# One table for the order of a decoder layer's steps, in place of a rank for each step

## The chip, the cores and the metric

The kernel runs on one core of one Trainium2 chip. The metric is the device time of one execution in microseconds (us). Three executions of the kernel before took 1594.57, 1595.76 and 1597.27 us; their median is 1595.76 us.

## What is computed

The input `x` is 8 batches of 256 tokens with 256 channels. One decoder layer is computed, cut here to its stages:

```
x = layernorm(x + attention(x))      # q, k, v projections, a short convolution of 4 taps and SiLU each,
                                     # the delta rule in chunks with the inverse of a triangular matrix,
                                     # depthwise convolutions of v with 3, 15 and 31 taps, two products of
                                     # them, softmax weights that mix three branches, an output product
x = layernorm(x + xattention(x, ctx))  # 5 sampled positions per head and query out of 120 context
                                       # rows, interpolated; scores, softmax over the 5, output product
x = layernorm(x + moe(x))            # router, best 2 of 8 experts, two products per expert
```

Everything is float32 at the interface.

## The kernel before

The work is cut into four stages per batch, each written as a generator that yields the name of each of its segments on every engine: F (the q, k, v projections, convolutions and SiLU), A (the delta rule and all that follows it to the first layer norm, `x1`), B (the sampled cross-attention: positions, tables, and for each of the 5 samples `k` and two halves a gather, distances and "hats") and R (the last sample, softmax over samples, output product, second layer norm, router and slots). A fifth, T, exists on DVE alone: the depthwise convolutions with 3, 15 and 31 taps, 98 instructions of the form `acc = v * w + acc` on 128x256 elements, that must all be done before PE's product `mix` in A.

The stages of four batches run together: one step of the pipeline is `run(A=stage_a(i + 1), B=stage_b(i), R=stage_r(i - 1), F=stage_f(i + 2), T=taps(i + 1))`. The step for A's batch 0 has no B and R, that for batch 1 no R, those for batches 2 to 6 have all, that for batch 7 has no F. After it come B of batch 7 with R of batch 6, then R of batch 7, then the eight experts (no part of the order at issue), and the last layer norm. The step is cut below at DVE's copy of `sums` (line 1295), A's first instruction on DVE.

What stands where in a step is set by `order(names)`: every engine walks the same list of (stage, segment) and emits the code of those segments in which it has a part. Engines run their own instructions in order and wait for each other with semaphores, so the list fixes the order of each engine's queue. Before, the list comes from ranks: A's 38 segments are the grid (number 0 to 37), each segment of B, R, F and T has the number of an A segment in `BESIDE`, and within a number the order is A, B, R, F, T. T's piece `n` stands at A's number `n` and has `TAPS_AT[n]` taps.

Names that the text uses: `INVERSE` is A's chain of 4x(128x128) products and transposes from `gram` to `aT`, in which PE, ACT and DVE take turns (DVE evicts `T2T`, `T8T`, `U`, `T32T`, `V`, `TT` and `aT`, line 1311); after it `u0`, `S0`, `u1`, `o1` (PE and ACT; DVE evicts `delta`, line 1338), `mix` (PE's product of `acc` and `kmix`), `ms` (product with `cmix`), the statistics `st` (DVE, line 1345) and `statT`, `hid` (fusion layer), `logit` (DVE's `lg`, line 1349), `fuse`, `gate`, `rms`, `oT` (line 1386), `attn` (line 1392) and `norm` (`x1`, line 1414). PE's products of `masks` with itself in 128x512 form are `stream`: they compute nothing that is kept and stand in front of some products of A. POOL does mask products of the inverse, the products `prod` of each sample with the query, the powers -0.5 and the scatter of rows. `score` is DVE's sum over `prod` (line 1581).

Of the kernel before, what the change touches and what calls it, by code (L numbers as in the profile page):

```python
# [22 lines left out]
P = 128  # L23
B, T, D = 8, 256, 256
NC = T // P
# [10 lines left out]
ROW, META = D + 8, 5  # L36
NTOK = B * P * NC

# [44 lines left out]
)  # L83
for j in range(B):
    PER[f"f_in{j}"], PER[f"out_done{j}"] = 16, 16
# [6 lines left out]
SEGMENTS = dict(  # L92
    A=["sums", "k_tok", "k_chan"] + INVERSE + LATE,
    B=(["x1T", "Qc", "off", "tables", "Qt", "first0", "first1"]
       + [f"{part}{k}{half}" for k in range(NK - 1) for half in range(2)
          for part in ("gather", "dist", "hats")]),
    R=["gather0", "gather1", "turn", "last", "max", "exp", "ctx", "ctxT", "xout", "norm", "x2T", "route",
       "top", "pos", "slots"],
    F=[name + part for name in "kvq" for part in ("", "_conv", "_act")],
)  # L100

TAPS_AT = [3, 3, 3, 5, 3, 4, 4, 4, 4, 3, 4, 4, 5, 2, 4, 9, 4, 4, 4, 6, 2, 4, 0, 3, 4, 4]
SEGMENTS["T"] = list(range(len(TAPS_AT)))
LAST = len(SEGMENTS["A"])

BESIDE = dict(
    A=range(LAST), T=range(len(TAPS_AT)),
    B=[0, 1, 2, 4, 6, 7, 8, 9, 10, 12, 12, 13, 14, 16, 17, 18, 19, 20, 21, 25, 26, 27, 27, 27,
       28, 30, 32, 33, 34, 34, 35],
    R=[2, 3, 4, 4, 6, 6, 6, 8, 9, 10, 11, 12, 13, 15, 17],  # L110
    F=[22, 23, 25, 25, 26, 26, 28, 28, 29],
)


def order(names):

    return [(name, segment) for n in range(LAST) for name in "ABRFT" if name in names
            for at, segment in zip(BESIDE[name], SEGMENTS[name]) if at == n]


def run(**stages):
# [9 lines left out]
def at_least(eng, semaphore, value):  # L131

    if not (isinstance(value, int) and value <= 0):
        eng.wait_ge(semaphore, value)
# [7 lines left out]
def bank_ring(ctx, nc, name, uses, banks):  # L142


    return dict(
        use={u: n for n, u in enumerate(uses)}, uses=len(uses), banks=banks,
        filled=ctx.enter_context(nc.semaphore(f"{name}_filled")),
        read=[ctx.enter_context(nc.semaphore(f"{name}_read{b}")) for b in range(len(banks))],
        per=[len(range(b, len(uses), len(banks))) for b in range(len(banks))])
# [34 lines left out]
def wait_filled(ring, eng, i, use):  # L184
    eng.wait_ge(ring["filled"], i * ring["uses"] + ring["use"][use] + 1)
    return bank_of(ring, use)
# [7 lines left out]
def decoder_layer(nc, x_tok, xT, ctxT, mask, wqkv, wb, convw, msw, kmix, cmix, fw1, fw1s, fb1, fw2,  # L194
# [6 lines left out]
    y_dram = nc.dram_tensor("y_rows", (NTOK + CAP, D), f32).ap()  # L201
    x2_dram = y_dram[0:NTOK, :].rearrange("(b p c) d -> b p c d", b=B, p=P)
    xe_dram = nc.dram_tensor("expert_in", (E * CAP, ROW), f32).ap()

    ctx = ExitStack()
    with ctx:
# [16 lines left out]
        psum = [ctx.enter_context(nc.psum_tensor(f"bank{b}", [P, 512], f32)) for b in range(8)]  # L223
        F = bank_ring(ctx, nc, "F", F_USES, psum[3:4])
        A = bank_ring(ctx, nc, "A", A_USES, psum[0:3])
        R = bank_ring(ctx, nc, "R", R_USES, psum[3:4])
        Bk = bank_ring(ctx, nc, "B", B_USES, psum[4:6])
        G = bank_ring(ctx, nc, "G", G_USES, psum[6:8])
# [217 lines left out]
        def _(sp):  # L446
            def f_load(i):

                at_least(sp, F["filled"], i * F["uses"])
                if not (isinstance(i, int) and i == 0):  # L450
                    wait_filled(A, sp, i - 1, "sums")
                sp.dma_start(xT_sb[:, :, :], xT[i, :, :, :]).then_inc(sem["xT_in"], 16)

            def a_loads(i):

                wait_filled_before(A, sp, i)
                sp.dma_start(xTf_sb[:, :, :], xT[i, :, :, :]).then_inc(sem["xTf_in"], 16)
# [97 lines left out]
        def _(pe):  # L555
# [59 lines left out]
            def per_head(i, use, lhsT, rhs, after=()):  # L615

                bank = take(A, pe, i, use, *after)
                for h in range(H):
# [6 lines left out]
            def stage_f(i):  # L625
                yield "k"
                pe.wait_ge(sem["xT_in"], total("xT_in", i, 16))
                if not (isinstance(i, int) and i < 3):
                    wait_read(R, pe, i - 3, "pos")
                chan_product(F, i, "k_proj", wqkv_sb[:, 1, :, :], xT_sb)  # L630
                yield "v"
                chan_product(F, i, "v_proj", wqkv_sb[:, 2, :, :], xT_sb)
                yield "q"
                chan_product(F, i, "q_proj", wqkv_sb[:, 0, :, :], xT_sb)

# [252 lines left out]
            def stage_r(i):  # L888
# [9 lines left out]
                if not (isinstance(i, int) and i + 2 >= B):  # L898
                    wait_read(F, pe, i + 2, "q_proj")
                turn_tiles(R, i, "ctxT", actx)  # L900
                yield "xout"
                token_product(R, i, "xout", cT, xwT_sb[:, 3, :, :], "ctxT")
                yield "x2T"
                pe.wait_ge(sem["x2"], total("x2", i, 2))
                turn_tiles(R, i, "x2T", x2)
                yield "route"
# [304 lines left out]
        def _(dve):  # L1211
# [59 lines left out]
            def taps(i):  # L1271

                begin(i, ("taps",))
                for n in range(len(TAPS_AT)):
                    yield n
                    for tap, scale, hf in TAP_ORDER[given["taps"]:given["taps"] + TAPS_AT[n]]:
                        w = msw_sb[scale][:, hf, tap:tap + 1]
# [673 lines left out]
```

## Time and profile before

| what | before |
|---|---|
| median of three executions | 1595.76 us |
| the profiled execution | 1600.05 us, its span 1598.2 us |
| one full step (DVE's `sums` to the next), batch 6 | 146.4 us |
| from `sums` to `mix` on PE in it | 98.2 us |
| from `mix` to the next `sums` | 48.2 us |
| busy over the span | PE 80%, DVE 66%, ACT 46%, POOL 25% |

The span holds the pipeline (31 to 1278 us) and then the experts and the last norm. A row of the timeline gives its start, its duration, engine, line, operation, what it writes and reads, how many, and in brackets how long the engine had been idle and what released it.

### The profile page before, as it was taken

The page shows a single profiled execution, that of the slowest core. Times are in us where ns is not written, and L with a number is a line of the kernel's source. Part 1 is how long each engine was busy: PE and PEld are TensorE (multiplying, and loading weights), DVE is VectorE, ACT ScalarE, POOL GpSimd, SP SyncE. Part 2 cuts the span into 40 slices and gives each one's busy share as a digit, 9 for nine tenths or more (in the row PEclk, how much of TensorE's full clock was granted, in tenths as well). Part 3 has the DMA queues.
Part 4 walks back from the last instruction along what each step waited for, and adds up shares of the span by engine and source line. Part 5 has one row for each costly group of instructions (what it writes and reads, how often), then busy time and mean ns, then how long its engine had stood idle before and what let it go on. Part 6 is the DMA issues. An engine that isn't in the chain of part 4 may idle for free. (4 is left out here: it accounts for less than half of the span.)

```text
span 1598.2 us, 25750 instructions
## 1 busy us (share of the span) xinstructions
PE 1284.7 (80%) x9008; PEld 1039.2 (65%) x9008; DVE 1055.2 (66%) x2387; ACT 737.7 (46%) x1185; POOL 397.5 (25%) x303
## 2 busy tenths in 40 slices
PE   4886898688879778887888798788765299999992
PEld 3674776576567557755765675576443189999992
DVE  4976865895689378748856893785343256776764
ACT  1321765476365636554653556366467033333320
POOL 4203103331322241133113222411112112322223
PEclk8998999899899989998999899899777599999996
DMA  7100000000100000000001000000200114444314
GB/s 301 45 1 24 5 1 21 8 22 1 28 8 15 8 22 11 11 22 9 22 1 28 9 15 2 21 9 14 105 11 13 49 22 104 125 138 108 96 21 125
DMA packets 37827, 64.07 MB, mean 40 GB/s; under 512 B 8573, under 2 KB 27494, under 8 KB 34762
## 3 DMA queue, kind: packets, MB, share of 16 engines
q1 hardware_dynamic: 28250, 44.75, 8.5%
q0 software_dynamic: 9456, 17.71, 5.1%
q8 instruction: 75, 1.23, 0.3%
q14 instruction: 46, 0.38, 0.1%
HBM read 39.36 MB, written 22.09 MB: 38 GB/s over the span
## 5 line engine op out<-in xcount | busy, mean ns | idle before, releaser
L1285 DVE SCALAR_TENSOR_TENSOR acc<-vpad,msw,acc 128x256 f32<-128x256 f32 x736 | 326.9, 513 | 5.1
L1000 ACT ACTIVATE nhat<-bank 120x512 f32<-120x512 f32 x320 | 174.0, 601 | 68.6 <-PE bank L557 67.9
L557 PE MATMUL bank<-ixp,sel 97*120 97x256 bf16 x640 | 116.1, 298 | 62.5 <-ACT nhat L1000 49.3
L1107 ACT ACTIVATE nhat<-nhat 120x2048 f32<-120x2048 f32 x80 | 153.5, 1919 | 4.4
L557 PE MATMUL bank<-masks 128*128 128x512 bf16 x496 | 133.8, 409 | 23.0 <-DVE o L1392 15.0
L1000 ACT ACTIVATE W<-bank 128x512 f32<-128x512 f32 x168 | 95.7, 598 | 106.6 <-PE bank L557 61.4
L1783 POOL TENSOR_TENSOR prod<-gs,Qs 128x512 f32<-128x512 f32 x40 | 52.4, 1310 | 369.7 <-ACT gs L1000 248.4
L557 PE MATMUL bank<-w_part,hT_part 128*128 128x256 f32 x1152 | 140.1, 284 | 0.0
L557 PEld LDWEIGHTS bank<-w_part,hT_part 128*128 128x128 f32 x1152 | 138.7, 192 | 0.0
L557 PE MATMUL bank<-xeT_part,w_part 128*128 128x512 f32 (+1 forms) x768 | 137.2, 340 | 1.5 <-DVE xeT_part L1595 1.5
L557 PEld LDWEIGHTS bank<-ixp,sel 97*120 97x120 bf16 x640 | 74.9, 143 | 92.1 <-ACT nhat L1000 71.3
L1833 POOL DMA_INDIRECT y_rows<-ye,yrow_i x48 | 77.3, 1610 | 224.6 <-DVE ye L1645 216.8
L557 PEld LDWEIGHTS bank<-xeT_part,w_part 128*128 128x128 f32 x768 | 119.7, 191 | 18.5 <-issue 1.9
L557 PEld LDWEIGHTS bank<-masks 128*128 128x128 bf16 x496 | 49.7, 103 | 79.7 <-issue 26.8
L1000 ACT ACTIVATE h<-bank,b 128x512 f32<-128x512 f32 (+1 forms) x128 | 72.0, 580 | 55.8 <-PE bank L557 46.3
L557 PE MATMUL bank<-nhat,tab 120*32 120x256 f32 x1280 | 91.8, 408 | 1.2 <-ACT nhat L1107 1.2
L1581 DVE TENSOR_REDUCE sc<-prod 128x32 f32<-128x512 f32 x40 | 27.3, 683 | 82.8 <-POOL prod L1783 82.7
L560 PE MATMUL bank<-masks,gT 128*128 128x128 f32 x320 | 52.6, 299 | 34.0 <-ACT gT L1000 34.0
L1000 ACT ACTIVATE gT<-bank 128x512 f32<-128x512 f32 x80 | 47.2, 592 | 60.8 <-PE bank L557 60.8
L557 PE MATMUL bank<-Tb,W 128*128 128x128 f32 x384 | 53.4, 298 | 24.3 <-DVE Tb L1311 24.3
L557 PEld LDWEIGHTS bank<-Tb,W 128*128 128x128 f32 x384 | 49.9, 209 | 34.1 <-issue 33.6
L1160 ACT ACTIVATE w_part<-w 128x2048 fp32r<-128x2048 f32 x8 | 15.4, 1919 | 116.2 <-PE bank L557 116.2
(257 smaller groups left out, 2540.2 us busy)
## 6 DMA issues: line engine op xcount, KB each, us to landing
w<-in_w SPq DMA_DIRECT2D x16, 1024.0 KB, 9.4
expert_in<-gs POOLq DMA_DIRECT2D x6, 1056.0 KB, 13.1
xe<-expert_in SPq DMA_DIRECT2D x8, 792.0 KB, 6.3
xT<-in_xT SPq DMA_DIRECT2D x8, 256.0 KB, 2.8
xT_fusion<-in_xT SPq DMA_DIRECT2D x8, 256.0 KB, 2.6
x_tok<-in_x_tok SPq DMA_DIRECT2D x8, 256.0 KB, 2.6
y_rows<-x SPq DMA_DIRECT2D x8, 256.0 KB, 3.6
fx<-y_rows SPq DMA_DIRECT2D x8, 256.0 KB, 5.1
```

Source lines behind the costliest of these rows:

```text
L557: return nc.tensor.matmul(o, lhsT, rhs, start=first, stop=last)
L560: return nc.tensor.transpose(o, a, eye if ident is None else ident)
L1000: nc.scalar.activation(dst, view(bank), func, **kw).then_inc(was_read(ring, use), 1)
L1107: act.activation(nhat[half][:, :, :], nhat[half][:, :, :], ACT.Relu, scale=-1.0, bias=1.0).then_inc(sem["nhat"], 1)
L1160: act.activation(w2_p[0][:, :, :], w2_sb[j][:, :, :], ACT.Copy)\
L1285: ins = dve.scalar_tensor_tensor(dst, src, w, dst, ALU.mult, ALU.add)
L1581: count_in(dve.tensor_reduce(sc[:, :, k, :], prod[k % 2][:, :, :, :], AX.X, ALU.add), name)
L1783: pool.tensor_tensor(prod[k % 2][:, :, :, :], gs[:, :, k % 2, :, :], split(Qs[:, :, :], XH), ALU.mult).then_inc(sem["prod"], 1)
L1833: pool.indirect_dma_start(out=y_dram, out_offset=bass.IndirectOffsetOnAxis(ap=yrow_i[j][:, t:t + 1], axis=0), in_=ye[j][:, t, :], in_offse ...
```

## The change

`BESIDE` and the list of 26 unequal pieces of taps go. T is cut into 49 pieces of two taps, and one table `ORDER` of 142 letters names the stage whose next segment follows; each stage's own order stays. Nothing is computed differently, and no instruction or wait is added or removed other than through the order.

```
-TAPS_AT = [3, 3, 3, 5, 3, 4, 4, 4, 4, 3, 4, 4, 5, 2, 4, 9, 4, 4, 4, 6, 2, 4, 0, 3, 4, 4]
+TAPS_AT = [2] * 49
 SEGMENTS["T"] = list(range(len(TAPS_AT)))
-LAST = len(SEGMENTS["A"])
-
-BESIDE = dict(
-    A=range(LAST), T=range(len(TAPS_AT)),
...
+ORDER = (
+    "A B T T B T T A B A R R T A T T R A R B R A T A T R B R A B T A T B T T T A R B T R A "
...
 def order(names):
-    return [(name, segment) for n in range(LAST) for name in "ABRFT" if name in names
-            for at, segment in zip(BESIDE[name], SEGMENTS[name]) if at == n]
+    ahead = {name: iter(SEGMENTS[name]) for name in names}
+    return [(name, next(ahead[name])) for name in ORDER if name in names]
```

In the segments of a full step the new list differs from the old in these places, besides the taps. At the start, B's `off` stands ahead of A's `k_chan`, R's `turn` ahead of `gramT`, and R's `last` and `max` around B's `tables`. In the middle, R's `x2T` stands behind B's `hats00` and `gather01`, and POOL's `slots` behind `V`. B's `dist20` and `hats20` move ahead of `u1` and `o1`. F's `k_conv` to `v_conv` move behind `o1`. B's `gather21` stands ahead of `ms`, `dist21` and `hats21` around `statT`, the whole of `gather30` to `gather31` behind `rms`, `hats31` behind `norm`, and F's `q_act` behind `oT`.

Line numbers of the kernel after are 3 lower. DVE's queue from the end of the inverse to the statistics, before:

```order
L1311 TENSOR_TENSOR Ta<-bank,Tb 128x512 x2
L1285 SCALAR_TENSOR_TENSOR acc<-vpad,msw,acc 128x256 x4
L1311 TENSOR_TENSOR Tn<-bank,masks 128x512 x2
L1246 TENSOR_SCALAR y<-pre,convw 128x256 x2
L1249 SCALAR_TENSOR_TENSOR y<-pre,convw,y 128x256 x6
L1285 SCALAR_TENSOR_TENSOR acc<-vpad,msw,acc 128x256 x3
L1338 TENSOR_TENSOR delta<-bank,rinv 128x256
L1285 SCALAR_TENSOR_TENSOR acc<-vpad,msw,acc 128x256 x4
L1581 TENSOR_REDUCE sc<-prod 128x2x16
L1256 SCALAR_TENSOR_TENSOR qk<-th,y 128x512
L1285 SCALAR_TENSOR_TENSOR acc<-vpad,msw,acc 128x256 x3
L1338 TENSOR_TENSOR delta<-bank,rinv 128x256
```

The same place after:

```order
L1308 TENSOR_TENSOR Ta<-bank,Tb 128x512 x2
L1308 TENSOR_TENSOR Tn<-bank,masks 128x512 x2
L1282 SCALAR_TENSOR_TENSOR acc<-vpad,msw,acc 128x256 x18
L1578 TENSOR_REDUCE sc<-prod 128x2x16
L1335 TENSOR_TENSOR delta<-bank,rinv 128x256 x2
L1243 TENSOR_SCALAR y<-pre,convw 128x256 x2
L1246 SCALAR_TENSOR_TENSOR y<-pre,convw,y 128x256 x6
L1253 SCALAR_TENSOR_TENSOR qk<-th,y 128x512
L1243 TENSOR_SCALAR y<-pre,convw 128x256 x2
L1246 SCALAR_TENSOR_TENSOR y<-pre,convw,y 128x256 x6
L1342 TENSOR_REDUCE st<-W_0 128x2x4
```

The last 18 taps stand in one block, and k's convolution (8 instructions), its SiLU, a `score` and both `delta` now stand behind the last tap.

PE's queue from `mix` (`acc,kmix`) to the statistics' transposes, before (`ixp,sel` are B's distances, `nhat,tab` a gather, `masks,gT` a gather's transposes, `xT,wqkv` a projection of F, `cmix` is `ms`):

```order
L557 MATMUL bank<-acc,kmix 128x256 x6
L557 MATMUL bank<-ixp,sel 120x256 x4
L557 MATMUL bank<-nhat,tab 32x256 x8
L557 MATMUL bank<-ixp,sel 120x256 x4
L560 MATMUL bank<-masks,gT 128x128 x4
L557 MATMUL bank<-cmix,W_0 128x256 x4
L560 MATMUL bank<-masks,gT 128x128 x4
L557 MATMUL bank<-ixp,sel 120x256 x4
L557 MATMUL bank<-xT,wqkv 128x256 x4
L557 MATMUL bank<-masks 128x512 x6
L560 MATMUL bank<-masks,st 12x128 x2
```

and after:

```order
L554 MATMUL bank<-acc,kmix 128x256 x6
L554 MATMUL bank<-xT,wqkv 128x256 x4
L554 MATMUL bank<-nhat,tab 32x256 x8
L554 MATMUL bank<-cmix,W_0 128x256 x4
L554 MATMUL bank<-xT,wqkv 128x256 x4
L554 MATMUL bank<-ixp,sel 120x256 x4
L557 MATMUL bank<-masks,gT 128x128 x4
L554 MATMUL bank<-masks 128x512 x6
L557 MATMUL bank<-masks,st 12x128 x2
```

Between `mix` and `ms` stand now v's projection and a gather, and no longer two groups of distances and the transposes that wait for ACT.

DVE's queue at the end of a step, before:

```order
L1386 TENSOR_TENSOR W_1<-W_1,rrms 128x512
L1581 TENSOR_REDUCE sc<-prod 128x2x16
L1392 TENSOR_TENSOR o<-bank,x_tok 128x512
L1403 BN_STATS bns<-o 128x6 x2
L1407 BN_AGGR mv<-bns 128x2 x2
L1409 TENSOR_SCALAR ve<-mv 128x2
L1414 TENSOR_SCALAR x<-o,mv,rstd 128x256 x2
```

and after:

```order
L1383 TENSOR_TENSOR W_1<-W_1,rrms 128x512
L1253 SCALAR_TENSOR_TENSOR qk<-th,y 128x512
L1389 TENSOR_TENSOR o<-bank,x_tok 128x512
L1400 BN_STATS bns<-o 128x6 x2
L1404 BN_AGGR mv<-bns 128x2 x2
L1406 TENSOR_SCALAR ve<-mv 128x2
L1411 TENSOR_SCALAR x<-o,mv,rstd 128x256 x2
L1578 TENSOR_REDUCE sc<-prod 128x2x16
```

The `score` of the fourth sample has gone from ahead of `attn`'s eviction to behind the norm, and q's SiLU has come in its place.

## Rows read from the trace of the kernel before

**Rows 1.** The page's first part: busy time, share of the span, instructions.

```profile
PE 1284.7 (80%) x9008; PEld 1039.2 (65%) x9008; DVE 1055.2 (66%) x2387; ACT 737.7 (46%) x1185; POOL 397.5 (25%) x303
```

**Rows 2.** DVE's first instruction of four steps, and the end of batch 7's.

```profile
31.01 0.18 DVE L1295 COPY sums<-bank 128x24 f32<-128x24 f32 x1 [6.62 <-PE bank L557]
...
141.63 0.18 DVE L1295 COPY sums<-bank 128x24 f32<-128x24 f32 x1 [0.17 <-PE bank L557]
...
270.18 0.18 DVE L1295 COPY sums<-bank 128x24 f32<-128x24 f32 x1 [0.90 <-PE bank L557]
...
858.80 0.18 DVE L1295 COPY sums<-bank 128x24 f32<-128x24 f32 x1 [2.34 <-PE bank L560]
...
1005.21 0.18 DVE L1295 COPY sums<-bank 128x24 f32<-128x24 f32 x1 [2.41 <-PE bank L557]
...
1144.73 0.74 DVE L1414 TENSOR_SCALAR x<-o,mv,rstd 128x256 f32<-128x256 f32 x2 [0.91 <-POOL rstd L1719]
```

**Rows 3.** Windows of batch 6's step: busy us (instructions), granted PE clock, DMA.

```profile
855.00:1002.00 147.00, 121.78 (x873) 94.14 (x873) 104.72 (x252) 79.27 (x128) 38.09 (x29) 0.92 0.05 14
...
888.00:891.00 3.00, 0.00 (x0) 0.00 (x0) 2.43 (x7) 1.57 (x4) 0.00 (x0) 0.50 0.00 0
```

**Rows 4.** DVE's waits in that step: us in total, times, longest.

```profile
DVE st L1345 <- ACT W L1000: 7.9, 1, 7.9
DVE sc L1581 <- POOL prod L1783: 7.7, 2, 4.9
...
DVE kn L1304 <- POOL rinv L1719: 2.1, 1, 2.1
```

**Rows 5.** DVE's timeline in that step, up to the last tap.

```profile
873.10 3.72 DVE L1285 SCALAR_TENSOR_TENSOR acc<-vpad,msw,acc 128x256 f32<-128x256 f32 x5
...
932.67 7.21 DVE L1285 SCALAR_TENSOR_TENSOR acc<-vpad,msw,acc 128x256 f32<-128x256 f32 x18
...
947.71 0.62 DVE L1246 TENSOR_SCALAR y<-pre,convw 128x256 f32<-128x256 f32 x2 [1.00 <-ACT pre L1000]
...
954.91 2.06 DVE L1285 SCALAR_TENSOR_TENSOR acc<-vpad,msw,acc 128x256 f32<-128x256 f32 x3
```

**Rows 6.** The timeline of POOL beside those taps, and two products of the inverse on PE.

```profile
872.67 2.69 POOL L1750 TENSOR_TENSOR Tb<-W,masks 128x512 f32<-128x512 f32 x2 [8.66 <-DVE W L1311]
...
892.24 3.62 PE L557 MATMUL bank<-Ta,W 128*128 128x128 f32 x16
...
901.20 2.02 PE L557 MATMUL bank<-Tb,W 128*128 128x128 f32 x16 [1.65 <-DVE Tb L1311]
```

**Rows 7.** The timeline of that step from `u0` to `attn`.

```profile
946.88 1.00 PE L557 MATMUL bank<-vb,Ta 128*128 128x64 f32 x8
...
957.03 2.86 PE L557 MATMUL bank<-acc,kmix 128*128 128x256 f32 x12 [0.21 <-DVE acc L1285]
...
965.42 3.49 PE L557 MATMUL bank<-cmix,W 128*128 128x256 f32 x8
...
969.58 0.69 DVE L1345 TENSOR_REDUCE st<-W 128x8 f32<-128x512 f32 x1 [7.91 <-ACT W L1000]
...
974.25 1.03 PE L557 MATMUL bank<-xT_fusion,fw 128*128 128x256 f32 x4
...
983.38 0.18 DVE L1349 TENSOR_TENSOR lg<-bank,fb 128x24 f32<-128x24 f32 x1 [4.51 <-PE bank L557]
...
992.94 0.69 DVE L1386 TENSOR_TENSOR W<-W,rrms 128x512 f32<-128x512 f32 x1 [1.85 <-POOL rrms L1719]
...
995.70 1.89 PE L557 MATMUL bank<-wo,W 128*128 128x256 f32 x8
...
999.13 0.68 DVE L1392 TENSOR_TENSOR o<-bank,x_tok 128x512 f32<-128x512 f32 x1
```

**Rows 8.** DVE's longest wait in the step of batch 7, same columns as rows 4.

```profile
DVE st L1345 <- ACT W L1000: 11.5, 1, 11.5
```

**Rows 9.** PE's timeline in the run of B (batch 7) with R (batch 6).

```profile
1184.28 1.12 PE L560 MATMUL bank<-masks,x 128*128 128x128 f32 x4 [3.23 <-DVE x L1414]
```

More of the change, by code:

```diff
@@ L100 @@
 )
-TAPS_AT = [3, 3, 3, 5, 3, 4, 4, 4, 4, 3, 4, 4, 5, 2, 4, 9, 4, 4, 4, 6, 2, 4, 0, 3, 4, 4]
+TAPS_AT = [2] * 49
 SEGMENTS["T"] = list(range(len(TAPS_AT)))
-LAST = len(SEGMENTS["A"])
-BESIDE = dict(
-    A=range(LAST), T=range(len(TAPS_AT)),
[L108 to L112, printed above, removed]
+ORDER = (
[4 rows of a table added]
+).split()
 def order(names):
-    return [(name, segment) for n in range(LAST) for name in "ABRFT" if name in names
-            for at, segment in zip(BESIDE[name], SEGMENTS[name]) if at == n]
+    ahead = {name: iter(SEGMENTS[name]) for name in names}
+    return [(name, next(ahead[name])) for name in ORDER if name in names]
 def run(**stages):
```

3 rows, old and new, of the table ORDER are left out of this document.

## The prediction, written before the changed kernel had run

> **What bounds the kernel now.** I read the page's first part first: no engine is full; PE is busy 80% of the span and DVE 66% [rows 1], so time lies in waits between engines. Then I cut the span at DVE's `sums` [rows 2]. The step of batch 0 takes 141.63 - 31.01 = 110.6 us, that of batch 1 128.6, the five full ones 1005.21 - 270.18 = 735.0, or 147.0 each, and batch 7's 139.5 to the first instruction of its norm. Together that is 1113.7 of 1598.2 us, and nearly all that the table orders.
>
> In the full step of batch 6 DVE is busy 104.7 of 147 us, PE 121.8, ACT 79.3 [rows 3]. It has two halves. From `sums` to `mix` on PE it is 957.03 - 858.80 = 98.2 us [rows 2, 7]. There DVE sets the pace: the last tap ends at 956.97 [rows 5], and PE starts `mix` 0.06 us later, released by `acc` [rows 7]. From `mix` to the next `sums` it is 1005.21 - 957.03 = 48.2 us, a chain through PE, ACT, DVE and POOL on which DVE mostly waits: 7.9 us for `ms` alone, 4.5 for `logit` [rows 4, 7]. So an instruction that leaves DVE's queue ahead of the last tap shortens the first half if it can stand in a wait of the second; and one of B's steps that leaves PE's or ACT's queue between two links of the chain shortens the second.
>
> **The first half, term by term.** (a) *Work moved behind the last tap.* K's convolution (8 instructions), its wait of 1.0, its SiLU, one `score` and a `delta` leave. Eight at the pitch of a tap, 7.21 / 18 = 0.40 [rows 5], are 3.2 us; with the wait [rows 5], and about 0.6 us of own time for the SiLU and for the `score`, that is -5.4 us. It is covered later by the 7.9 us wait [rows 4]; without that cover it would come back whole.
> (b) *Waits that get filled.* DVE waits 2.1 us for POOL's power ahead of `kn`; the new list has 5 taps more and four small operations of B there. It waits 7.7 - 4.9 = 2.8 us for R's last `prod` [rows 4]; the new list puts `turn` ahead of `gramT` on PE, ACT and POOL, so that `prod` runs before POOL's four mask products. Other waits of this half (for `sce`, `xout`, `route`) are each about 1 us or less. Of these I take -5.5.
> (c) *A new wait at `mix`.* The last 18 taps are one block, 7.2 us, behind `aT`. PE's steps from `u0` on need `TT`; before, they ran from 946.88 to shortly before 957.03 [rows 7], about 9.5 us, with a gather and a projection between, and the new list leaves as much there. So PE reaches `mix` about 2 us after the last tap: +2.0. K's convolution starts as late.
> (d) *Contention and clock.* Two pieces of taps (T7, T8) now stand beside POOL's mask products. Five taps beside two such products took 3.72 us [rows 5, 6] where 5 x 0.40 = 2.0 would do. Lower end 0, if they miss POOL; upper end 2 x 1.7, if all four products meet them. I take +1.0. In the same stretch PE waits more for DVE: a product of 16 ran in 3.62 us at the low clock and in 2.02 at the high one [rows 6], and the granted clock was 0.50 after PE had been idle [rows 3]. Lower end 0, upper end one evicted pair, 1.6; I take +0.5.
> The sum is -7.4, so about 90.8 us.
>
> **The second half.** (e) `mix` to `st` took 969.58 - 957.03 = 12.5 us [rows 7]. PE's `cmix` could start only at 965.42, because two groups of B's distances and transposes, paced by ACT, stood ahead of it. Now only a projection and a gather do, about 2.7 us, so `ms` is read out at about 7.7; but DVE has k's convolution, its SiLU and v's convolution to do first, 3.2 + 0.6 + 3.2 with a `delta` and ACT's turns between, about 8.8. So DVE is late next: -3.7.
> (f) `st` to `hid` took 4.7 us [rows 7]. The distances, transposes and both streams of six now follow here: +0.9.
> (g) `hid` to `oT` (974.25 to 992.94, 18.7 us [rows 7]) stays: ACT gets one weights step more ahead of the first gelu, and two groups of B's fewer behind it. 0.
> (h) `oT` to `attn`'s eviction was 999.13 - 992.94 = 6.2 us [rows 7]. The `score` in front waited for POOL until 998.5, though PE's product, 995.70 + 1.89, was done at 997.6 [rows 7]: -1.5. Q's SiLU in its place hides behind PE. The `score` comes back after the norm, where DVE waits 2.3 us for `sums` anyway [rows 2].
> (i) B's distances behind `attn` delay `sums` by about 0.2; and the filler ahead of `oT` now runs early, PE then idles some 4 us while DVE and POOL do `rms`, and `oT` and `attn` may run at the low clock. Against 1.89 us for `attn` now [rows 7] that is at most +2.7 (the bound: double of `oT`, filler and `attn`); below it is 0. I take +1.0 with the 0.2: +1.2.
> The sum is -3.1, and a full step loses 7.4 + 3.1 = 10.5, to 136.5 us. Five give -52.5.
>
> **The other steps.** Batch 1 has no R, hence not the 2.8 us wait, and its second half is like the full one: -8. Batch 0 has neither B nor R, so nothing is in the chain's way; only k's convolution moves, partly into the wait of (c): -3. Batch 7 has no F: nothing of (a), but also no convolution that holds up `st`, where DVE waited 11.5 us [rows 8]; with only a gather between `mix` and `ms` about 5.5 of them go, on top of (b), (c), (d), (f), (h) and (i), -1.4 together, and of B's work that leaves the stretch to `logit`, for which I take -4: -11. In the run of B with R, PE stood 3.2 us in front of `x2T` [rows 9] with B's distances behind it; now they go first: -3. The rest, from R of batch 7 on, stays.
>
> The sum is -52.5 - 8 - 3 - 11 - 3 = -77.5 us. The profiled execution took 1600.05 with its span of 1598.2, and the median of the runs is 4.3 lower; from the median, 1595.8 - 77.5 = 1518 us.
>
> **Rivals.** *The chain of the inverse is not as ready as DVE would need it* (chance 0.2). Between `T8T` and `U` DVE now has 22 taps, 18 of them in one block, and 20 ahead of `V`. Where PE and ACT are late, DVE waits with the taps still to come, and (b) comes back as new waits; PE has only 25 of 147 us to spare [rows 3]. With (b) at half, (d) at its top, and (e) at two thirds (PE and ACT late in B's work), a full step gains 10.5 - 2.7 - 2.0 (d) - 1.2 = 4.6 us, the kernel with the other steps in proportion 34: 1562 us. For it: PE's high load. Against it: PE's idle stretches are where DVE was late.
>
> *More waits vanish, and the clock holds* (0.12). (c) at 1, (d) and (i) at 0, (b) 1 us more: a full step gains 10.5 + 1.0 + 1.5 + 1.2 + 1.0 = 15.2 us, and the sum is 1595.8 - 76 - 29 = 1491.
>
> *The shared read path* (0.1). Taps read two operands from SBUF, as POOL's mask products do; five of them lost 1.7 us beside 2.69 us of POOL [rows 5, 6]. If each operation of POOL holds a tap up for its whole length, four mask products and a `prod` of about 1.3 us each can take 5.4 more of DVE instead of my 1.0; the step gains 6.1, all seven give about -47: 1549.
> The Trainium skill has a rule for this: by "SBUF — State Buffer", section "SBUF: two separate sides", the port pair that DVE and GpSimd share is an exclusive lock, held for a whole instruction, and a DVE operation with two SBUF inputs takes part in it. By that rule the blocks of taps beside POOL's work are the wrong place, and the sum would be that of this rival; the trace agrees that they slow each other, and shows a loss of 1.7, less than POOL's 2.69 us.
>
> *Slower than before* (0.04). PE falls to its low clock in the chain of the inverse, since it now waits in front of DVE's blocks of taps: each product of 16 costs 1.6 us more [rows 6], and there are ten from `T8T` to `aT`. Seven of them at the low clock (11 us in a step) use up the gain; all ten make a step 5.5 us slower, the kernel about 1625. Against it: the mean granted clock over the step was 0.92, and the 0.50 stood where PE had nothing to do [rows 3]; the new list gives it less such time.
>
> *It does nothing measurable* (0.03): the two halves trade, as when `mix` waits for PE by all that DVE gains; 1596.
>
> **How the numbers follow.** 0.51 stays for the forecast, 1518, its own range 1500 to 1540. I leave out the far case of a slower kernel, the case of no change, and most of the worse part of the first rival: 1494 to 1556 holds about 0.8. A measurement of this kernel tells 0.2%, about 3 us. Faster by more: 0.93; within: 0.03; slower: 0.04.
>
> **What would show it.** In a full step of the new trace: `sums` to `sums` near 136.5 us; `mix` about 91 after `sums` and released by PE's own `o1`, not by `acc`; `st` 9 us after `mix`; no wait of DVE for `prod` ahead of `attn`; `kn` without its 2 us wait. The forecast is wrong if DVE shows waits of more than 2 us at `U` or `V`, if the granted clock is low between `T8T` and `aT`, or if `mix` stays 98 us behind `sums`.

## The result, and the profile after

| what | before | after | forecast |
|---|---|---|---|
| median | 1595.6 us (4 runs) | 1522.9 us (4 runs, 1520.99 to 1523.00) | 1518 (1494 to 1556) |
| ratio | | 0.9541, 95% interval 0.9524 to 0.9557 | 0.951 |
| profiled execution, its span | 1600.05, 1598.2 | 1522.89, 1521.0 | |

The kernel is 4.6% faster, and the forecast held. The profiled execution of before lay 4.5 us above its median and that of after on its median, so the spans differ by 77.2 us and the medians by 72.7. The steps below add up to the 77.2.

Two things that the text needs. `on` is DVE's product with `rrms` (line 1383), the input of `oT`. And the steps of batches 3, 4 and 5 are one piece of code in a loop of the program; `sums` of batches 4, 5 and 6 are the first instructions behind the loop's back edge or its end ("behind the back edge" below), those of the other batches are not.

The page's first part after:

```profile
PE 1255.5 (83%) x8954; PEld 1030.8 (68%) x9008; DVE 1087.3 (71%) x2387; ACT 741.8 (49%) x1185; POOL 389.0 (26%) x303
```

Against [rows 1] DVE is busy 32 us more with the same 2387 instructions, since more of them run beside POOL (`on` takes 7.5 us more in all, the norm of `x1` 5.9, the taps 3.9); PE is busy 29 us less (54 of its records are missing, and the granted clock over a full step rose from 0.92 to 0.96). What went is mostly idle time.

DVE's `sums` of six steps, and the end of batch 7's (those of before: [rows 2]):

```profile
30.65 0.18 DVE L1292 COPY sums<-bank 128x24 f32<-128x24 f32 x1 [6.26 <-PE bank L554]
...
136.86 0.18 DVE L1292 COPY sums<-bank 128x24 f32<-128x24 f32 x1 [0.16 <-PE bank L554]
...
261.12 0.17 DVE L1292 COPY sums<-bank 128x24 f32<-128x24 f32 x1
394.12 0.17 DVE L1292 COPY sums<-bank 128x24 f32<-128x24 f32 x1
529.34 0.18 DVE L1292 COPY sums<-bank 128x24 f32<-128x24 f32 x1 [2.02 <-issue]
...
802.57 0.18 DVE L1292 COPY sums<-bank 128x24 f32<-128x24 f32 x1 [2.09 <-issue]
937.07 0.17 DVE L1292 COPY sums<-bank 128x24 f32<-128x24 f32 x1
...
1064.68 1.58 DVE L1411 TENSOR_SCALAR x<-o,mv,rstd 128x256 f32<-128x256 f32 x2 [0.92 <-POOL rstd L1716]
```

| stretch | before | after | measured | forecast |
|---|---|---|---|---|
| step of batch 0 | 110.6 | 106.2 | -4.4 | -3 |
| step of batch 1 | 128.6 | 124.3 | -4.3 | -8 |
| five full steps | 735.0 | 676.0 | -59.0 | -52.5 |
| batch 7, to the norm | 139.5 | 127.6 | -11.9 | -11 |
| B of batch 7 with R of batch 6, to R's last norm | 106.4 | 108.3 | +1.9 | -3 |
| all that follows (and -0.4 at the start) | 347.1 | 348.0 | +0.5 | 0 |

The five full steps lost 14.6, 11.4, 11.6, 9.6 and 11.9 us. In the step of batch 6 the last tap ended 89.2 us after `sums` (98.2 before), `mix` started at 90.8 (98.2), `st` at 99.6 (110.8), `hid` at 104.4 (115.5), `lg` at 112.8 (124.6), `on` at 122.0 (134.1), `attn`'s eviction at 129.4 (140.3). DVE's waits in that step, after (against [rows 4]):

```profile
DVE lg L1346 <- PE bank L554: 7.8, 1, 7.8
DVE o L1389 <- PE bank L554: 3.0, 1, 3.0
DVE qk L1253 <- ACT th L1022: 2.7, 2, 2.0
DVE sums L1292 <- issue: 2.1, 1, 2.1
...
DVE kn L1301 <- PE bank L557: 0.7, 1, 0.7
```

The 7.9 us for `st` and the 7.7 for `prod` are gone, and the wait ahead of `kn` fell from 2.1 to 0.7. In their place stand 3.3 us more for `lg`, 3.0 for `attn`'s product (`o`) and 2.1 us of "issue" (idle time for which the profile shows no releaser) in front of `sums`. The timeline around `mix` (against [rows 5, 7]; the first row is the last 15 of the 18 taps):

```profile
885.70 6.02 DVE L1282 SCALAR_TENSOR_TENSOR acc<-vpad,msw,acc 128x256 f32<-128x256 f32 x15
...
892.95 0.39 PE L554 MATMUL bank<-u,Tn 128*128 128x64 f32 x2
...
893.39 2.81 PE L554 MATMUL bank<-acc,kmix 128*128 128x256 f32 x12
...
894.46 2.46 DVE L1246 SCALAR_TENSOR_TENSOR y<-pre,convw,y 128x256 f32<-128x256 f32 x6
...
898.86 1.35 PE L554 MATMUL bank<-cmix,W 128*128 128x256 f32 x5
...
902.14 0.67 DVE L1342 TENSOR_REDUCE st<-W 128x8 f32<-128x512 f32 x1
```

`acc` was ready at 891.72; PE reached `mix` 1.67 us later, straight from `o1`'s products and with no wait in brackets. `st` starts without a wait too: DVE comes from v's convolution.

### The profile page after: what moved, and what is told of

Same layout as the page of the kernel before. It is cut to its first block, busy times and chain, and to the rows that moved or that the text cites. A ratio compares the mean times of both kernels' runs of the same rounds, so it can differ in the third digit from the quotient of the medians.

```text
span 1521.0 us, 25692 instructions
## 1 busy us (share of the span) xinstructions
PE 1255.5 (83%) x8954; PEld 1030.8 (68%) x9008; DVE 1087.3 (71%) x2387; ACT 741.8 (49%) x1185; POOL 389.0 (26%) x303
## 4 chain that ended last, share of the span: by engine, by line
PE 44%; DVE 34%; issue 12%; ACT 5%; POOL 3%; DMA 1%; DVEq 1%; SPq 0%; POOLq 0%; ACTq 0%
PE bank L554 40%; DVE acc L1282 12%; PE bank L557 4%; DVE Tb L1308 2%; DVE Ta L1308 2%; DVE actx L1493 2%; ACT nhat L1104 2%; ACT nhat L997 1%; DVE Ta L1322 1%; DVE XT L1320 1%; DVE x L1411 1%; DVE gs L1486 1%; DVE o L1369 1%; POOL o L1765 1%; DVE loc L1444 1%
## 5 line engine op out<-in xcount | busy, mean ns | idle before, releaser
L1282 DVE SCALAR_TENSOR_TENSOR acc<-vpad,msw,acc 128x256 f32<-128x256 f32 x736 | 330.8, 518 | 5.6
L554 PE MATMUL bank<-ixp,sel 97*120 97x256 bf16 x640 | 110.3, 290 | 28.8 <-ACT nhat L997 22.6
L554 PE MATMUL bank<-masks 128*128 128x512 bf16 x442 | 117.2, 398 | 12.9 <-issue 9.1
L554 PE MATMUL bank<-nhat,tab 120*32 120x256 f32 x1280 | 88.3, 399 | 1.8 <-ACT nhat L1104 1.8
L557 PE MATMUL bank<-masks,W 128*128 128x128 f32 x288 | 52.3, 316 | 41.4 <-DVE W L1383 36.9
L557 PEld LDWEIGHTS bank<-masks,W 128*128 128x128 f32 x288 | 36.5, 160 | 56.7 <-DVE W L1383 40.9
L1584 DVE TENSOR_TENSOR hT_part<-h,hT_part 128x768 fp32r<-128x768 f32 x64 | 61.3, 959 | 2.2
L1636 DVE TENSOR_TENSOR ye<-bank,b 128x512 f32<-128x512 f32 x24 | 16.6, 691 | 61.3 <-PE bank L554 60.7
L1722 POOL TENSOR_TENSOR th<-qk 128x512 f32<-128x512 f32 x16 | 16.8, 1050 | 167.1 <-DVE qk L1253 167.1
```

The lines of the kernel that those rows point to most:

```text
L554: return nc.tensor.matmul(o, lhsT, rhs, start=first, stop=last)
L557: return nc.tensor.transpose(o, a, eye if ident is None else ident)
L1282: ins = dve.scalar_tensor_tensor(dst, src, w, dst, ALU.mult, ALU.add)
L1584: dve.tensor_tensor(parts[1], x, parts[0].bitcast(f32), ALU.subtract)\
L1636: dve.tensor_tensor(ye[j][:, 2 * n:2 * n + 2, :], bank[:, :].rearrange("p (t d) -> p t d", t=2), b2_sb[j][:, :].unsqueeze(1).broadcast_to( ...
L1722: pool.tensor_tensor(sq[:, t, :, :], qk[:, t, :, :], qk[:, t, :, :], ALU.mult)\
```

## Experiments

All edits but two are moves in the list of a full step, shown by stage and segment; the letters of `ORDER` follow from it. A `T` is a piece of two taps, `T(6)` stands for six taps. Each run was timed beside runs of the kernel before on its chip; the ratio is to those, and "after" (0.9541) is the one to compare with. "Step" is that of batch 5: 146.3 us before, 136.7 after.

**1. The old second half.**

```diff
-Amix Fk_act Fv Fv_conv Bgather21 Ams Fv_act Fq Fq_conv Bdist21 AstatT Bhats21 Ahid Alogit Afuse Agate Arms
-Bgather30 Bdist30 Bhats30 Bgather31 AoT Fq_act Bdist31 Aattn Anorm Bhats31
+Amix Fk_act Fv Fv_conv Fv_act Bgather21 Bdist21 Ams Bhats21 Fq Fq_conv AstatT Fq_act Ahid Bgather30 Alogit
+Afuse Bdist30 Agate Bhats30 Arms Bgather31 Bdist31 AoT Bhats31 Aattn Anorm
```

> The order after, but from mix on as before: B's gather21 and dist21 ahead of ms, hats21 ahead of k's projection for q, gather30 to dist31 spread over logit, fuse, gate and rms, hats31 ahead of attn, q's SiLU behind statT. Theory (the two halves of a step add up, and in the changed kernel the second half gave 4.4 of the 11.8 us of a full step): mix to st goes back from 8.8 towards 12.5 us, the front keeps its 91 us; 4.4 us in each of five full steps and 3 to 4 in those of batches 1 and 7, so about 1552 us. Rival (the work only trades places; what the front gained could be had with either tail because DVE's wait for ms soaks it up): less than 10 us, 1523 to 1533.

1550.6 us, 0.9721 (0.9703 to 0.9738); step 139.8. `mix` came at 89.4, as in the changed kernel's step of batch 3, and `st` 14.6 to 15.4 us after it instead of 8.7, waiting for ACT's `W`. First DVE's waits in batch 6's step, then two rows of its timeline between `mix` and `ms`:

```profile
DVE sc L1578 <- POOL prod L1780: 4.9, 1, 4.9
...
DVE st L1342 <- ACT W L997: 4.4, 1, 4.4
```

```profile
928.97 0.63 ACT L1022 ACTIVATE th<-y 128x512 f32<-128x512 f32 x1 [3.68 <-DVE y L1246]
...
930.23 1.09 PE L557 MATMUL bank<-masks,gT 128*128 128x128 f32 x4 [4.00 <-ACT gT L997]
```

The theory held in the main: undoing the second half costs 28 of the 73 us. But the halves don't simply add up. `mix` to the next `sums` took 50.4 us, 2.3 more than before. The last two rows show where they go: v's SiLU stands on ACT ahead of the eviction `gT`, and it waits until DVE is through both convolutions, of which before only v's stood there. PE waits for `gT` ahead of `ms`.

**2. K's projection, convolution and SiLU back ahead of the last taps,** with a `delta` and a `score`. The taps are cut into pieces of one here.

```diff
-AaT T(6) Au0 T(12) Bgather20 AS0 Bdist20 Au1 Fk Bhats20 Ao1 Fk_conv Amix Fk_act
+AaT Fk T(7) Au0 Fk_conv T(3) AS0 T(4) Bgather20 Au1 Bdist20 Fk_act T(4) Bhats20 Ao1 Amix
```

> The order after, but k's projection, convolution and SiLU, one delta and one score ahead of the last taps, as before (taps behind aT in pieces of 7, 3, 4 and 4). Theory (what left DVE's queue ahead of the last tap is what the first half gained): the last tap ends 5.4 us later, the 1.6 us by which mix came behind it go, so mix comes 3.8 us later; st comes about 1 us sooner after mix, since DVE has one convolution less there. +2.8 us in each of seven steps with F: about 1542 us. Rival (the gain came from PE's order and from the waits that were filled, not from this move): the last tap moves, but mix hardly does, under 1 us a step, at most 1530 us.

1559.8 us, 0.9769 (0.9753 to 0.9785); step 141.6. The last tap ended 5.0 us later (94.2), `mix` started 3.5 later: as the theory had it. But `mix` to `st` got longer, 9.9 us instead of 8.7, where 1 us less was expected:

```profile
785.32 2.46 DVE L1283 SCALAR_TENSOR_TENSOR acc<-vpad,msw,acc 128x256 f32<-128x256 f32 x4
...
787.83 4.54 PE L555 MATMUL bank<-acc,kmix 128*128 128x256 f32 x12 [2.24 <-DVE acc L1283]
...
794.77 0.62 DVE L1244 TENSOR_SCALAR y<-pre,convw 128x256 f32<-128x256 f32 x2 [6.66 <-ACT pre L998]
```

PE stood 2.24 us in front of `mix` and then took 4.54 us for its 12 products instead of 2.81, at a granted clock of 0.57 in 788 to 792. With the convolution behind the last tap PE doesn't stand there, so the move gave the 3.5 us and 1.7 more in the product. Undoing it costs 37 us, more than undoing any other part.

**3. R's `turn` back behind `gramT`.**

```diff
-Agram T T Rturn AgramT Rlast
+Agram T T AgramT Rturn Rlast
```

> The changed kernel, with R's turn back behind gramT on PE, ACT and POOL, as before. Theory (turn ahead of gramT is what took away DVE's wait for R's last prod): prod comes behind POOL's four mask products, DVE waits up to 2.8 us for it; the four taps behind gram's eviction get 0.7 us shorter without prod beside them: +2 us in five steps, 1533 us. Rival (the other order fills that wait or it is lost again to POOL beside DVE): within 3 us of 1523.

1536.4 us, 0.9622 (0.9601 to 0.9642); step 139.9. `T2T`'s eviction went from 36.1 to 38.0 us after `sums`, and the wait was there again:

```profile
DVE sc L1578 <- POOL prod L1780: 3.7, 1, 3.7
```

POOL's `prod` alone, and DVE's four taps beside two mask products but no longer beside `prod`, 4.33 us in the changed kernel:

```profile
839.33 1.26 POOL L1780 TENSOR_TENSOR prod<-gs,Qs 128x512 f32<-128x512 f32 x1
```

```profile
828.89 3.34 DVE L1282 SCALAR_TENSOR_TENSOR acc<-vpad,msw,acc 128x256 f32<-128x256 f32 x4
```

The theory held for the wait. `mix` came 2.0 us later: 3.7 us of wait, less the 1.0 that the four taps and 0.5 that the subtraction of the scores' maximum no longer lose beside POOL. The kernel lost 13.5 us where the theory said 10, because in these steps `on` to `attn`'s eviction also grew, from 7.4 to 8.7 us; why is not shown.

**4. One group of distances back ahead of `ms`.**

```diff
-Bgather21 Ams Fv_act Fq Fq_conv Bdist21
+Bgather21 Bdist21 Ams Fv_act Fq Fq_conv
```

> The order after, but one group of B's distances (dist21) back between the gather and ms. Theory (PE's order between mix and ms is what cut mix to st): ms is read out about 2.5 us later, at 10 us after mix instead of 7.7, DVE is no longer the late one, st comes 1.5 to 2.5 us later; about +2 us in seven steps, 1537 us. Rival (DVE's two convolutions alone set st): the delay stays within DVE's 8.8 us, no change.

1526.3 us, 0.9567 (0.9551 to 0.9583), not to be told from after. `st` now waited for `ms`, but 0.6 us and no more:

```profile
905.51 0.69 DVE L1342 TENSOR_REDUCE st<-W 128x8 f32<-128x512 f32 x1 [0.55 <-ACT W L997]
```

The rival was the nearer one: one group fits beside DVE's two convolutions, and PE had `ms` ready 0.6 us before DVE came for it (902.14 against 901.5, when ACT had evicted it). PE's queue from `mix` to `ms` is the same here as in run 1, which held `st` up by 5.9 us. The difference is ACT's queue: here v's SiLU stands behind `ms`, and PE waited 0.23 us for `gT` instead of 4.00.

**5. `dist31` ahead of `oT`.** In the changed kernel the end of the step had become longer. Its rows:

```profile
919.58 2.54 PE L554 MATMUL bank<-masks 128*128 128x512 bf16 x11 [0.16 <-issue]
...
924.53 1.25 POOL L1791 TENSOR_TENSOR x_bo<-x,xb 128x512 f32<-128x512 f32 x1
924.58 1.76 DVE L1383 TENSOR_TENSOR W<-W,rrms 128x512 f32<-128x512 f32 x1 [1.06 <-POOL rrms L1716]
...
926.39 0.66 PE L557 MATMUL bank<-masks,W 128*128 128x128 f32 x4 [4.27 <-DVE W L1383]
...
929.51 2.46 PE L554 MATMUL bank<-wo,W 128*128 128x256 f32 x8
```

The filler ran early, PE idled 4.27 us, and from `oT` to the end of `attn` it took 931.97 - 926.39 = 5.6 us; 3.9 before. Edit:

```diff
-AoT Fq_act Bdist31 Aattn
+Bdist31 AoT Fq_act Aattn
```

> The order after, but B's dist31 ahead of oT instead of behind it. In the changed kernel PE ran the filler ahead of oT early, idled 4.3 us, and then worked 5.6 us from oT to the end of attn at a granted clock of 0.56 to 0.87, where it had taken 3.9 before. Theory (idle PE, low clock, and dist31 in the way): with 0.7 us of distances and their transposes ahead of oT and the filler later, oT to attn takes 3.5 to 4 us: -2 us in seven steps, 1509 us. Rival (PE waits for ACT's eviction in the new place and oT comes late, or the clock is low all the same): 0 to +1 us a step, 1523 to 1530.

1500.4 us, 0.9397 (0.9379 to 0.9415); step 133.0, so faster than after by 22 us. The same place, and the windows over it in both kernels (us, busy us with counts of PE, PEld, DVE, ACT and POOL, granted clock, DMA); first the run:

```profile
909.91 0.66 PE L557 MATMUL bank<-masks,W 128*128 128x128 f32 x4 [1.48 <-DVE W L1383]
...
911.25 1.99 PE L554 MATMUL bank<-wo,W 128*128 128x256 f32 x8
...
908.00:914.00 6.00, 4.48 (x25) 3.05 (x23) 3.14 (x3) 1.66 (x4) 2.34 (x3) 1.00 0.00 0
```

then the changed kernel:

```profile
925.00:931.00 6.00, 4.61 (x20) 3.68 (x21) 2.03 (x2) 2.57 (x5) 1.82 (x2) 0.72 0.00 0
```

`oT` to the end of `attn` took 3.3 us at a granted clock of 1.00. `on` to `attn`'s eviction went from 7.4 to 5.2 us, and a further 1.3 us came at the start of the steps behind the loop's back edge, where PE starts `gram` 8.2 us after `sums` instead of 9.5.

**6. 30 filler products ahead of `oT`.**

```diff
-                stream(A, i, "oT", 12)
+                stream(A, i, "oT", 30)
```

> The changed kernel, with 30 filler products ahead of oT instead of 12 (B's dist31 stays behind oT). It adds about 18 x 0.22 = 4 us of PE work that is kept nowhere, in the 4.3 us in which PE idled. Theory (PE's idle time ahead of oT makes the clock low for oT, distances, transposes and attn): oT to attn runs at the high clock, about 1.5 us shorter, and the start of the next step 1 us shorter: -2.5 us in seven steps, 1505 us. Rival (the position of dist31 made the gain, and the clock falls all the same, or the filler ends after on and holds oT up): 1520 to 1530 us.

1513.4 us, 0.9478 (0.9458 to 0.9497). `on` to `attn`'s eviction went from 7.4 to 5.8 us with `dist31` where it was, at a granted clock of 1.00 (646 to 652, the same stretch of batch 4's step): most of run 5's gain there is the clock, not the place of the distances. But the steps in the loop hardly got shorter (136.5 to 137.0), since PE now stalled at their end:

```profile
517.56 0.59 PE L554 MATMUL bank<-masks 128*128 128x512 bf16 x2 [1.99 <-issue]
520.60 0.59 PE L554 MATMUL bank<-masks 128*128 128x512 bf16 x1 [2.45 <-issue]
520.98 3.41 PE L554 MATMUL bank<-headsel,th 128*128 128x128 f32 x16
```

`attn`'s eviction to `sums` took 10.0 to 10.6 us there, with a granted clock of 0.58 in 520 to 524, and 5.1 outside the loop. About half the expected gain was lost to that. What the engine does in these 1.99 and 2.45 us the profile does not show.

**7. Run 5, with `gather30` ahead of `rms`.**

```diff
-Agate Arms Bgather30
+Agate Bgather30 Arms
```

> The order of the run with dist31 ahead of oT, and also B's gather30 ahead of rms. Then POOL's x_bo (1.25 us) comes before the power for rrms and not beside DVE's on. Theory (on took 1.76 us instead of 0.69 because POOL's x_bo runs beside it): on is 1.0 us shorter; x_bo stands in POOL's wait for rms; -0.8 us in seven steps, 1495 us. Rival (x_bo now delays rrms or stands beside another operation of DVE on the same chain): no change, or +0.5 a step, up to 1504 us.

1498.4 us, 0.9379 (0.9355 to 0.9402), not to be told from run 5. `on` took 0.69 us, as the theory had it, but POOL's `rrms` was ready later:

```profile
906.53 0.69 DVE L1383 TENSOR_TENSOR W<-W,rrms 128x512 f32<-128x512 f32 x1 [1.85 <-POOL rrms L1716]
```

`on` ended 0.7 to 0.8 us earlier in the step. The mechanism is shown, the gain in time is not.

**8. Run 5, with four taps away from POOL.** The dearest place of POOL beside DVE in the changed kernel:

```profile
816.65 2.69 POOL L1747 TENSOR_TENSOR Tb<-W,masks 128x512 f32<-128x512 f32 x2 [6.20 <-DVE W L1308]
817.08 4.33 DVE L1282 SCALAR_TENSOR_TENSOR acc<-vpad,msw,acc 128x256 f32<-128x256 f32 x4
...
819.29 1.44 POOL L1780 TENSOR_TENSOR prod<-gs,Qs 128x512 f32<-128x512 f32 x1
...
821.34 0.68 DVE L1320 TENSOR_TENSOR XT<-XT,masks 128x512 f32<-128x512 f32 x1
```

```diff
-Agram T T Rturn AgramT   ...   T T T T T T Bgather20
+Agram Rturn AgramT       ...   T T T T T T T T Bgather20
```

> The order of the run with dist31 ahead of oT, and the two pieces of taps that stood ahead of gramT (4 taps, 4.3 us beside POOL's two mask products and prod instead of 1.7) moved to the end of the last block, which is then 22 taps. Theory (DVE and POOL hold each other up, and the last block has 1.6 us to spare in front of mix): the evictions of the inverse come about 2.9 us earlier, mix too; -2.9 us in each of the steps with R, less in the others: about 1483 us. Rival (DVE then waits for ACT's transposed gram or does XT beside POOL at the same loss, and the last tap is late again): at most 1 us a step, 1493 to 1500 us.

1502.6 us, 0.9411 (0.9393 to 0.9429), no faster. The expectation failed by its rival:

```profile
800.27 1.76 DVE L1320 TENSOR_TENSOR XT<-XT,masks 128x512 f32<-128x512 f32 x1 [0.78 <-ACT XT L997]
801.44 1.71 POOL L1780 TENSOR_TENSOR prod<-gs,Qs 128x512 f32<-128x512 f32 x1
802.06 1.64 DVE L1322 TENSOR_TENSOR Ta<-XT,masks 128x512 f32<-128x512 f32 x1
```

`XT`, 0.68 us in the changed kernel, took 1.76 in the taps' place, `Ta` after it 1.64, and `XT` waited 0.78 for ACT. `T2T`'s eviction came 1.4 us earlier, not 2.9, less than the four taps cost when alone (1.67). In the last block they cost their 1.67 again. The full steps of the loop still got 0.3 to 0.4 us shorter; what made up for it stands in the steps of batches 0 and 7, where the 12 products of `mix` took 4.5 and 5.5 us instead of 2.8.

**9. Run 7, with k's projection ahead of `aT`, and `pos` later where B runs with R alone.**

```diff
-ATT AaT ... Au1 Fk Bhats20        in the run without A:  Bhats01 Rpos Bgather10 Bdist10
+ATT Fk AaT ... Au1 Bhats20                               Bhats01 Bgather10 Bdist10 Rpos
```

> The order of the run with dist31 ahead of oT and gather30 ahead of rms, with two more edits that are read in different stretches. First: F's k projection (1.95 us of PE between u1 and o1) ahead of aT, where PE waits 1.4 us for DVE. Theory (PE's own chain u0 to o1 makes mix late by 1.6 us): o1 ends about 1.3 us earlier, aT's eviction comes 0.6 us later, mix about 0.9 us earlier: -0.9 us in seven steps. Rival (ACT's round trip for u, or the last tap, now sets it): 0. Second: in the run of B (batch 7) with R (batch 6) alone, R's pos behind B's dist10, since PE idled 3.6 us for DVE's ohs in front of it. Theory: x1 of batch 7 to x2's norm goes from 108.3 back to about 105 us. Rival (the clock or POOL's prod beside DVE made that stretch longer): 107 to 108. Together about 1489 us, by both rivals 1498.

1496.1 us, 0.9376 (0.9356 to 0.9397). `mix` came at 88.8 us in batch 3's step instead of 89.4, so PE's chain was what it waited for. The gain is 0.6 and not 0.9, because PE now stands in front of `mix` for DVE's second `delta`:

```profile
873.51 2.83 PE L558 MATMUL bank<-acc,kmix 128*128 128x256 f32 x12 [0.61 <-DVE delta L1339]
```

The run of B with R went to 105.9 us; in it PE's wait in front of `pos`, in the changed kernel:

```profile
1111.86 0.80 PE L554 MATMUL bank<-ohs,masks 128*128 128x128 f32 x2 [3.64 <-DVE ohs L1541]
```

and in this run:

```profile
1086.07 0.80 PE L558 MATMUL bank<-ohs,masks 128*128 128x128 f32 x2 [1.57 <-DVE ohs L1545]
```

The three steps behind the back edge lost 1.3 us at their start again (`gram` at 9.5; the granted clock was 0.66 in 651 to 655), so little shows in the sum.

**10. Run 9, with `ms` ahead of v's projection.**

```diff
-Fk_act Fv Fv_conv Bgather21 Ams Fv_act Fq Fq_conv Bdist21 AstatT Bhats21 Ahid
+Fk_act Bgather21 Ams Fv Fv_conv Bdist21 AstatT Bhats21 Ahid Fv_act Fq Fq_conv
```

> As the run before in this call, and ms ahead of v's projection and convolution on every engine: PE does mix, a gather, ms, then v's projection; DVE does k's SiLU and st, then v's convolution; q's projection and convolution go behind hid, where DVE waits 7.8 us for logit. Theory (in the changed kernel DVE's two convolutions and PE's v projection set mix to st at 8.8 us): ms is read out 6.3 us after mix and st starts there, -2.5 us in seven steps, about 1472 us; lg keeps its 8.4 us behind hid, since its wait covers 3.1 us more. Rival (the 3.1 us of v's and q's convolutions come back ahead of lg or hid, or k's SiLU now makes st late): under 1 us a step, 1484 to 1492.

1500.9 us, 0.9408 (0.9391 to 0.9425). `mix` to `st` fell from 8.5 to 6.4 us (-2.1), `hid` to `lg` rose from 8.4 to 10.6: the rival. V's SiLU waited for ACT, behind the gelu of `hid`, and q's convolution behind it ended as `lg` was due:

```profile
DVE vpad L1257 <- ACT th L1026: 7.5, 1, 7.5
```

**11. Run 5, with `hats31` and its `score` back ahead of `attn`.**

```diff
-AoT Fq_act Aattn Anorm Bhats31
+AoT Fq_act Bhats31 Aattn Anorm
```

> The order of the run with dist31 ahead of oT (1500.4 us), with B's hats31, and so the fourth sample's score, back ahead of attn, as before. Theory (term h: the score in front of attn's eviction waits for PE's transposes, ACT and POOL's prod): prod runs about 1.5 us later than DVE could evict attn, attn comes 1.0 to 1.5 us later; the next sums comes later by as much in the steps that are not looped, and by 0.7 us less where the loop's back edge costs DVE 2.0 us, since the score no longer stands directly in front of it: +1.0 us in seven steps, about 1508 us. Rival (with dist31 early the score is ready, and the end of the step gets shorter by its 0.7 us): 1494 to 1500 us.

1512.2 us, 0.9473 (0.9458 to 0.9487); step 134.4. `attn`'s eviction came 2.5 us later, behind the `score`:

```profile
925.97 0.69 DVE L1578 TENSOR_REDUCE sc<-prod 128x32 f32<-128x512 f32 x1 [2.64 <-POOL prod L1780]
926.58 0.68 DVE L1389 TENSOR_TENSOR o<-bank,x_tok 128x512 f32<-128x512 f32 x1
```

The step grew by 1.4 to 1.6 us in the loop, and the full steps of batches 2 and 6 by 3.6 and 2.0. The theory held in kind; its 1.0 us a step was too small.

**12. Run 9, with five filler products ahead of `Qc`.**

```diff
+                stream(Bk, i, "Qc", 5)
                 chan_product(Bk, i, "Qc", xwT_sb[:, 2, :, :], x1T, "x1T")
```

> The order of the run with k's projection ahead of aT (1496.1 us), and five filler products (1.3 us of PE, kept nowhere) ahead of B's Qc, where PE idles 0.7 us in the steps outside the loop and 2.0 behind the loop's back edge, and then ran Qc in 2.9 us instead of 2.0. Theory (that idle time takes the clock down, and all up to gram's eviction comes 1.3 us late in three steps and in the run of B with R): -1.3 us in four places, +0.6 in the three steps where the wait is too short, about 1493 us. Rival (the clock falls by PE's load over a longer stretch than this wait, or five more instructions stall the loop as 18 did): 1496 to 1502 us.

1496.7 us over five runs, 0.9375 (0.9362 to 0.9387), the same as run 9. In the profiled execution the steps behind the back edge began as those outside the loop (`kn` at 4.0, not 4.7) and two of them took 131.6 and 131.9 us instead of 133.0. But that execution (1491.02 us) was the fastest of the five by 5 us, and in the step of batch 3, which got 2.5 us longer, `mix` took 4.5 us instead of 2.8. Over all runs nothing is left of the gain. Runs 7, 9 and 12 can't be told apart; all beat both kernels by their intervals, before by 6.2%.

## Why the prediction was right, and where not

**The sum is closer than its parts.** The forecast was -77.5 and the profiled executions differ by -77.2, but the full steps gave 6.6 us more than forecast and the other stretches 6.8 less; that they cancel is luck. The mechanism held: what left DVE's queue ahead of `mix` and PE's and ACT's ahead of `ms` made the gain. Undone one at a time, the second half (run 1), k's move (run 2) and `turn` (run 3) cost 28, 37 and 13.5 us, together 78 against the 73 gained, so between them they account for it, and overlap a little.

**First half, -7.4 forecast and -7.4 in batch 6, but by terms that cancel.** In the step of batch 3, whose start does not lie behind the loop's back edge, `mix` moved from 98.2 to 89.4, -8.8; in batches 4 to 6 a low clock at the start (0.66 in 803 to 808, against 1.00 in 394 to 399, the start of batch 3), of which no term spoke, gives 1.3 to 1.4 back.
(a) -5.4: undoing it moved the last tap by 5.0 us (run 2). Right. That the wait of 2.24 us in front of `mix` also costs 1.7 us in the product was not seen.
(b) -5.5: the waits for `prod` went as forecast, and that for `kn` fell from 2.1 to 0.7. Measured by itself is only `turn`, 2.0 us at `mix` (run 3). Against it, PE starts `gram` later than before, 8.2 us after `sums` instead of 6.9, which no term had.
(c) +2.0: 1.67 measured, mostly PE's own chain (run 9 takes 0.6 of it away).
(d) +1.0 for contention: right in size at another place. T7 and T8 lost nothing (1.67 us for the four); the four taps behind `gram` lost 2.67 us, 1.0 more than the five of before [rows 5, 6], since `prod` now stands there as well. The +0.5 for the clock was too little: 1.3 in three steps.

**Second half, -3.1 forecast; -4.5 in the step of batch 6, which is not followed by the back edge, and -2.3 in that of batch 5, which is.** (e) -3.7: 12.5 became 8.7, and DVE is late next, to 0.1 us. Its reason was half right: run 4 puts one group of distances back and costs almost nothing, and run 1 holds `ms` up with that same group because v's SiLU stands ahead of it on ACT. (f) +0.9 was +0.2; (g) 0 was -1.1. (h) -1.5 is real, and larger: 2.5 (run 11). (i) +1.2 was too small; in its stretch it hid (h). Here `on` to `attn`'s eviction grew from 6.2 to 7.4: `on` itself took 1.07 us more beside POOL's `x_bo`, and PE ran `oT` to `attn` at 0.72 of the clock, 1.7 us longer than before, where I had taken 1.0; in the steps of batches 1, 2 and 7 the stretch took even 8.4 to 8.6. From `attn`'s eviction to `sums` it takes 5.1 us instead of 6.1 in the step of batch 6, and 7.1 to 7.2 in the loop, where 2.0 us of "issue" come on top. No term had that, nor that the first instruction of the norm, which now meets the fourth sample's `prod` on POOL, takes 1.26 us instead of 0.41.

**The other steps.** *Batch 1, -8 forecast, -4.3 came.* The failed step is "like the full one, without the 2.8 us". `mix` came 2.4 us earlier and the second half got 1.9 shorter, both less than the full step's. DVE without R's work ran ahead of PE, and (b) came back as new waits at the inverse: 7.6 us in front of `Tb` in this step after, 3.9 before.

```profile
DVE Tb L1308 <- PE bank L554: 7.6, 6, 2.7
```

That is the first rival's mechanism, in the one step where it holds. *B with R, -3 forecast, +1.9 came.* The failed step is that only `x2T` was looked at. Its wait fell from 3.23 [rows 9] to 0.74 us, but the same edit brings `route`, `top` and `pos` close together, and PE then waited 3.64 us for `ohs` (1.24 before); run 9 takes 2.4 us back by moving `pos` alone. *Batches 0 and 7* came within 1.4 and 0.9 us.

**The rivals.** In the full step DVE has no wait at `U` or `V`, and the clock over it was 0.96: neither the first rival nor the slower one. *More waits vanish* would have taken 15.2 us off each full step; only batch 2's came near (14.6), the others lost 9.6 to 11.9. *The shared read path* is real, and only its price was wrong. The Trainium skill's "SBUF — State Buffer", section "SBUF: two separate sides", has an exclusive lock held for a whole instruction, and the trace agrees: a DVE operation with two inputs in SBUF that met one of POOL's ended a fixed time after POOL's did. `on` ended 0.55 us after `x_bo` (both begin at 924.5, run 5), `Ta` 0.55 us after `prod` (run 8), and so did all eight `XT` of the changed kernel that begin beside one of POOL's mask products. The first three taps from 817.08 on ended 0.28 us after POOL's three operations. POOL pays as well when it meets DVE: `prod` took 1.44 there, 1.71 in run 8 and 1.26 where DVE stood still (run 3). The 1549 us did not come, since T7 and T8 stand behind POOL's last mask product and lost nothing; the taps meet one operation of POOL more than before, for 1.0 us, and DVE's `XT` and `Ta` meet POOL's mask products in both kernels. What stands there pays about the same whether it is a tap or a mask product (run 8): moving the taps away did not help, because the next instruction takes the loss.

## What to carry over

Look at who is idle in front of a join: work that leaves the late engine's queue ahead of it counts until the other engine is the late one (run 2: 5.0 us at the last tap, 3.5 at `mix`), and more if the other engine's clock falls while it waits. Look at every engine's queue for what stands ahead of a link, also at the one that only evicts (runs 1 and 4). A filler product must stand against the wait it is to cover, with nothing between that can run early. When an edit takes one wait away, read the next three instructions of the same stage for the one it pushes together, and check the steps in which a stage is missing by themselves.

## What the hardware showed that was not expected

- DVE's first instruction behind a loop's back edge starts 2.0 to 2.1 us late in the changed kernel, put down to "issue"; the profile doesn't show what it is. Before, DVE waited 2.3 to 2.6 us for PE in the same place ([rows 2], 858.80) and it cost nothing; after, the `score` stands right in front and it is in the open: `attn`'s eviction to `sums` takes 7.1 to 7.2 us in the loop and 5.1 outside. With 18 more instructions on PE (run 6) PE itself stopped twice there, for 1.99 and 2.45 us.
- At the low clock 16 products of `headsel` took 3.41 us and at the high one 1.95; 12 of `mix` 4.54 for the most part at the low one, and 2.81. PE had idled 2.24 us just before `mix`, and 1.99 and 2.45 us with three products between them ahead of `headsel`. Whether the start of a step behind the back edge fell to the low clock differed between kernels that differ elsewhere (runs 5 and 9), and in run 7 between its steps, and what decides it stays open: the filler of run 12 held it in one execution, and the time over five did not move.
- DVE's operation on 128x512 with both inputs in SBUF took 0.68 us alone and 1.5 to 1.8 beside POOL, ending 0.55 us after POOL's; POOL's own took 1.26 to 1.28 alone and up to 1.77 beside DVE. DVE's sum over `prod`, with one input, took 0.69 us beside a mask product (at 826.24) as it does alone, but the norm's `TENSOR_SCALAR`, also with one, went from 0.41 to 1.26 us beside `prod`.
